# Moving the genre columns, two additions and one matmul between engines in a mixture-of-experts kernel

### What is the reference?

```python
var = jnp.mean(x * x, axis=-1, keepdims=True)
xn = rms_w * (x * jax.lax.rsqrt(var + EPS))
gate = xn @ wg_W + wg_b + (genre_embed @ gg_W + gg_b)
gate_w = jax.nn.softmax(gate, axis=-1)
topk_w, topk_i = jax.lax.top_k(gate_w, TOP_K)
cw = jnp.sum(jax.nn.one_hot(topk_i, E, dtype=x.dtype) * topk_w[..., None], axis=-2)
h1 = jax.nn.relu(jnp.einsum('bsh,ehm->bsem', x, W1) + b1)
h2 = jax.nn.relu(jnp.einsum('bsem,emn->bsen', h1, W2) + b2)
out_e = jnp.einsum('bsen,enh->bseh', h2, W3) + b3
return jnp.einsum('bseh,bse->bsh', out_e, cw)
...
x_q = (x.astype(jnp.float32) / s_in).astype(jnp.float8_e4m3fn)
k_q = (kernel.astype(jnp.float32) / s_k).astype(jnp.float8_e4m3fn)
y = jnp.dot(x_q.astype(jnp.float32), k_q.astype(jnp.float32), preferred_element_type=jnp.float32)
return y * (s_in * s_k)
```

### What was edited?

The copies of the condition into `genre_lhs` go from VectorE to ScalarE, with a semaphore of their own. `h1_low(2)` on VectorE stands ahead of the second `choose`. The warm-up tile shrinks from 512 to 128 columns, read four times over by a broadcast. In the first unit's first layer, one product of the second output moves behind the last product of the first output. GpSimd adds bias and residual of the second half's first piece; VectorE keeps those of the second piece. The order of the two stores is unchanged.

```diff
-        warm = sb("warm", [P, N], BF16)
+        warm = sb("warm", [P, P], BF16)
...
-                sp.wait_ge(y_out_ready[h], n)
+                if n == 1 and h == 1:
+                    sp.wait_ge(pool_out_ready, 1)
+                else:
+                    sp.wait_ge(y_out_ready[h], 1)
...
+            y_part, x_part, bias = out_parts(*PIECES[1][:3])
+            pool.wait_ge(ffn_bias_loaded, 16)
+            pool.wait_ge(y_bf_ready[1], 1)
+            link(pool.tensor_tensor(y_part, y_part, bias, ALU.add))
+            pool.tensor_tensor(x_part, x_part, y_part, ALU.add).then_inc(pool_out_ready, 1)
...
+            act.wait_ge(consts_ready, 2)
+            act.wait_ge(cond_loaded, 16)
+            for b in range(B):
+                act.activation(genre_lhs[0:G, b * PB:(b + 1) * PB], condT[:, b:b + 1].to_broadcast([G, PB]), ACT.Copy)\
+                    .then_inc(genre_lhs_ready, 1)
             high_part(1, 0)
...
-            dve.wait_ge(consts_ready, 2)
-            dve.wait_ge(genre_loaded, 64)
-            for b in range(B):
-                dve.tensor_copy(genre_lhs[0:G, b * PB:(b + 1) * PB], condT[:, b:b + 1].to_broadcast([G, PB]))\
-                    .then_inc(genre_lhs_ready, 1)
-
...
             h2_low(0)
+            h1_low(2)
             choose(rest, second, chosen2)
             link(dve.tensor_tensor(chosen1[:, :, :], chosen1[:, :, :], chosen2[:, :, :], ALU.add))
             dve.wait_ge(prob_ready, 1)
             link(dve.reduce_sum(prob_sum[:, :], prob[:, :, :], AX.X))
-            h1_low(2)
...
-            for h, c0, c1, n in PIECES[1:]:
+            for h, c0, c1, n in PIECES[2:]:
...
+            wide = warm[:, :].unsqueeze(1).to_broadcast([P, HT, P])
             for _ in range(WARM_UP):
-                pe.matmul(z1[1][:, :], warm[:, 0:P], warm[:, :], start=True, stop=True)
+                pe.matmul(z1[1][:, :].rearrange("p (t q) -> p t q", q=P), warm[:, :], wide, start=True, stop=True)
...
-                for m in range(MT):
-                    hi, lo = (w[0][:, 0, 0, m * P:(m + 1) * P] for w in (w_hi, w_lo))
-                    pe.matmul(z1[m][:, :], hi, x_hi[:, 0, :], start=True, stop=False)
-                    pe.matmul(z1[m][:, :], lo, x_hi[:, 0, :], start=False, stop=False)
+                cols = [slice(m * P, (m + 1) * P) for m in range(MT)]
+                pe.matmul(z1[0][:, :], w_hi[0][:, 0, 0, cols[0]], x_hi[:, 0, :], start=True, stop=False)
+                pe.matmul(z1[0][:, :], w_lo[0][:, 0, 0, cols[0]], x_hi[:, 0, :], start=False, stop=False)
+                pe.matmul(z1[1][:, :], w_hi[0][:, 0, 0, cols[1]], x_hi[:, 0, :], start=True, stop=False)
                 pe.wait_ge(bias_loaded, 48)
...
                 pe.wait_ge(x_lo_ready, 1)
-                for m in range(MT):
-                    pe.matmul(z1[m][:, :], w_hi[0][:, 0, 0, m * P:(m + 1) * P], x_lo[:, 0, :], start=False, stop=True)\
-                        .then_inc(z1_ready, 1)
+                pe.matmul(z1[0][:, :], w_hi[0][:, 0, 0, cols[0]], x_lo[:, 0, :], start=False, stop=True).then_inc(z1_ready, 1)
+                pe.matmul(z1[1][:, :], w_lo[0][:, 0, 0, cols[1]], x_hi[:, 0, :], start=False, stop=False)
+                pe.matmul(z1[1][:, :], w_hi[0][:, 0, 0, cols[1]], x_lo[:, 0, :], start=False, stop=True).then_inc(z1_ready, 1)
```

More of the change, by code:

```diff
@@ L192, in adaln_ffn @@
         gate_w_loaded = sem("gate_w_loaded")
+        cond_loaded = sem("cond_loaded")
         genre_loaded = sem("genre_loaded")
@@ L261, in adaln_ffn @@
         y_out_ready = [sem("y_out_ready0"), sem("y_out_ready1")]
+        pool_out_ready = sem("pool_out_ready")
         first_biased = sem("first_biased")
@@ L339, in _ @@
                 pool.memset(order[:, :, e:e + 1], float(E - e)).then_inc(consts_ready, 1)
-            pool.dma_start(condT[:, :], cond.rearrange("b g -> g b"), allow_slow_non_contiguous=True).then_inc(genre_loaded, 16)
+            pool.dma_start(condT[:, :], cond.rearrange("b g -> g b"), allow_slow_non_contiguous=True).then_inc(cond_loaded, 16)
             pool.dma_start(genre_rhs[0:G, :], gg_W).then_inc(genre_loaded, 16)
@@ L893, in _ @@
             pe.wait_ge(genre_lhs_ready, 2)
+            pe.wait_ge(genre_loaded, 48)
             pe.matmul(misc[1][:, 0:E], genre_lhs[:, :], genre_rhs[:, :], start=True, stop=True).then_inc(gate_bias_ps, 1)
@@ L977, in _ @@
             for _ in range(FILL):
-                pe.matmul(z2[0][:, :], warm[:, 0:P], warm[:, :], start=True, stop=True)
+                pe.matmul(z2[0][:, :].rearrange("p (t q) -> p t q", q=P), warm[:, :], wide, start=True, stop=True)
             pe.wait_ge(mixed, U - 1)
```

### Where does the old version spend its time?

The page is one execution under the profiler, slowest core; times in us unless marked ns, Lnnn a source line. Parts: engine busy times, 40 slices in busy tenths (PEclk is TensorE's granted clock), DMA queues, the critical chain, the costliest instruction groups (busy, mean ns, idle before and its releaser), DMA issues.

```text
span 108.4 us, 1468 instructions
## 1 busy us (share of the span) xinstructions
PE 102.1 (94%) x456; PEld 78.9 (73%) x457; DVE 85.3 (79%) x129; ACT 83.2 (77%) x115; POOL 67.7 (62%) x93
## 2 busy tenths in 40 slices
PE   5999999899999999999999999999999999999750
PEld 2666887587888888878788888787888878878420
DVE  1669999993444749999999989666699999889941
ACT  4359989986979888888888888888867999862170
POOL 6935691079999999999999999889980000000000
PEclk9999999999999999999999999999999999999999
DMA  1677213101199754553089100000000000200002
GB/s 64 199 211 197 90 48 106 39 0 48 36 289 358 256 206 106 186 183 96 10 208 352 68 0 0 0 0 0 6 0 0 0 0 0 97 0 0 0 0 97
DMA packets 8534, 9.64 MB, mean 89 GB/s; under 512 B 1640, under 2 KB 7120, under 8 KB 8528
## 3 DMA queue, kind: packets, MB, share of 16 engines
q1 hardware_dynamic: 8256, 9.43, 28.0%
q10 hardware_dynamic: 144, 0.13, 0.4%
q0 software_dynamic: 128, 0.00, 0.1%
HBM read 9.01 MB, written 0.56 MB: 88 GB/s over the span
## 4 chain that ended last, share of the span: by engine, by line
PE 91%; DVE 5%; issue 1%; ACT 1%; DVEq 0%
PE z L837 12%; PE z L839 12%; PE z L838 12%; PE z L808 6%; PE z L809 6%; PE z L812 6%; PE y L872 3%; PE y L874 3%; PE y L873 3%; PE misc L872 3%; PE misc L874 3%; PE misc L873 3%; PE z L793 3%; PE z L852 2%; PE misc L798 2%; PE z L853 2%
## 5 line engine op out<-in xcount | busy, mean ns | idle before, releaser
L348 POOL TENSOR_TENSOR w_lo<-w_raw,w_hi 128x256 fp32r<-128x256 f32 (+1 forms) x23 | 30.1, 1312 | 4.1 <-ACT w_hi L425 2.6
L541 DVE TENSOR_TENSOR h_lo<-h,h_hi 128x1024 fp32r<-128x1024 f32 x16 | 22.7, 1422 | 6.9 <-ACT h_hi L435 6.8
L442 ACT ACTIVATE h<-z,bias_cols 128x512 f32<-128x512 f32 x30 | 20.1, 680 | 5.3 <-PE z L839 4.7
L432 ACT ACTIVATE h<-z,bias_cols 128x512 f32<-128x512 f32 x32 | 20.8, 686 | 4.4 <-PE z L812 3.8
L547 DVE TENSOR_TENSOR h_lo<-h,h_hi 128x1024 fp32r<-128x1024 f32 x15 | 20.1, 1341 | 4.9 <-ACT h_hi L450 4.8
L837 PE MATMUL z<-h_hi,w_hi 128*128 128x512 f32 x56 | 22.2, 396 | 0.4 <-issue 0.4
L839 PE MATMUL z<-h_lo,w_hi 128*128 128x512 f32 x56 | 22.2, 397 | 0.0
L358 POOL CAST w_hi<-w_raw 128x256 fp32r<-128x256 f32 (+1 forms) x19 | 18.6, 981 | 5.7 <-DVE cw L647 5.7
L838 PE MATMUL z<-h_hi,w_lo 128*128 128x512 f32 x56 | 22.2, 396 | 0.0
L435 ACT ACTIVATE h_hi<-h 128x1024 fp32r<-128x1024 f32 x16 | 17.0, 1062 | 0.5
L450 ACT ACTIVATE h_hi<-h 128x1024 fp32r<-128x1024 f32 x15 | 15.9, 1061 | 0.4
(11 more groups left out here) (183 smaller groups left out, 161.5 us busy)
## 6 DMA issues: line engine op xcount, KB each, us to landing
cw_bc<-cw_rows SPq DMA_DIRECT2D x8, 512.0 KB, 5.0
w_raw<-in_L_cond_W_dram SPq DMA_DIRECT2D x8, 256.0 KB, 3.0
w_raw<-in_L_cond_W_dram SPq DMA_DIRECT2D x15, 128.0 KB, 2.7
x_tok<-in_x_dram SPq DMA_DIRECT2D x2, 256.0 KB, 3.1
out_dram<-x_tok SPq DMA_DIRECT2D x1, 256.0 KB, 2.0
out_dram<-x_tok SPq DMA_DIRECT2D x2, 128.0 KB, 1.7
w_raw<-in_L_cond_W_dram ACTq DMA_DIRECT2D x1, 128.0 KB, 3.2
bias_rows<-in_L_cond_b_dram SPq DMA_DIRECT2D x2, 8.0 KB
```

The source lines that it names most:

```text
L348: pool.tensor_tensor(w_lo[l][:, e % SLOTS, :, :], w_raw[l][:, e % 2, :, :], w_hi[l][:, e % SLOTS, :, :].bitcast(F32), ALU.subtract).then_i ...
L432: act.activation(h1[:, slot, m, :], z1[m][:, :], ACT.Relu, bias=bias_col(1, e, m)).then_inc(h1_ready, 1)
L442: act.activation(h2[:, slot, m, :], z2[m][:, :], ACT.Relu, bias=bias_col(2, e, m)).then_inc(h2_ready, 1)
L541: dve.tensor_tensor(h1_lo[:, slot, :, :], h1[:, slot, :, :], h1_hi[:, slot, :, :].bitcast(F32), ALU.subtract).then_inc(h1_lo_ready, 1)
```

### What were the times without the change?

| | before |
|---|---|
| median of 3 runs | 111.08 us (110.91 to 111.1) |
| the profiled execution, its own time | 110.18 us |
| its span | 108.4 us |
| TensorE matmuls busy | 102.1 us, 94% |
| VectorE busy | 85.3 us, 79% |
| ScalarE busy | 83.2 us, 77% |
| GpSimd busy | 67.7 us, 62%, the last of it at 81.3 us |
| share of the chain that ended last | TensorE 91%, VectorE 5%, ScalarE 1%, issue 1% |
| longest wait of a matmul between 20 and 99 us | 0.4 us, once, at line 837 |

### What was expected?

The prediction took TensorE to bound the kernel from its first matmul to 99 us. Minus 0.55, minus 0.15 and plus 0.7 us summed to nothing, giving 111.05 us, between 110.5 and 111.7.

### Faster or slower?

Run time went up by 1.2%.

The changed kernel took 112.09 us (median of 4 runs, 111.73 to 112.69), the kernel before 111.0 us beside it (4 runs, 109.93 to 111.1): ratio 1.0117, 95% interval 1.0064 to 1.0171. It was slower in these runs, where about no change was forecast.

The account below looks back on a forecast made before the run.

Parts of the forecast that it names:

- the rest of the head: Before and around the first layer: smaller memset, genre copies off VectorE and reordered first layer together give minus 0.15 us.
- the tail: At the end: GpSimd's bias and residual for piece one end at 106.4 us, delaying both ordered stores; plus 0.7 us.
- the smaller memset starts the warm-up sooner: At the kernel's start: the memset, 0.27 us before, shrinks and the warm-up starts some 0.15 us sooner.
- The pause at 21 us: TensorE's wait for VectorE's low part behind the gate's second choice goes when that subtraction moves ahead; minus 0.55 us.
- As TensorE finds no other wait up to 99 us, all of this reaches the end: After the removed pause: TensorE meets no further wait before 99 us, so the full 0.55 us shortens the kernel.
- nearly dense: In the head: TensorE's stream has few gaps, so earlier warm-up, moved copies and reordering give only 0.15 us.
- The feared price: Slower case in the tail: GpSimd's additions take 1.11 us each beside VectorE; tail pays 1.35 us, total about 111.7 us.

### Why was the prediction wrong?

The prediction summed three terms to nothing: minus 0.55 us for VectorE's low part `h1_low(2)` ahead of the gate's second choice, minus 0.15 us for the rest of the head, plus 0.7 us for the tail. 111.05 us was forecast, and 112.09 us measured. What failed is that the head was only credited with gains. It left out a start that differs from run to run, put at nothing, and that GpSimd's supply of weights could bound TensorE. The two don't weigh alike.

**The main cause of the measured 1.1 us is that all four runs of the changed kernel fell into an upper group of spans; like for like, the edits account for only some 0.3 us.** The spans of nearly every kernel here fall into two groups, whose medians are 1.2 us (kernel before) and 1.7 us (changed kernel) apart, and these four lay in the upper one, at 109.9 to 110.9 us. The same kernel run again 12 times took 110.66 us against 110.55 us, ratio 1.0008 (0.9964 to 1.0053), with 7 of 12 spans at 108.4 to 108.9 us. The first four runs lay 1.43 us above this repeat, and those of the kernel before 0.45 us above their own repeat, which with the 0.11 us makes the 1.09 us, by arithmetic alone. Two traces of the changed kernel, one of each group, show what a high run is made of. In the high one the input landed at 4.44 us and TensorE ran 512 columns in 0.42 us (the 1.2 GHz level) until about 7.8 us; in the low one it landed at 4.11 us and TensorE ran them in 0.23 us (near 2.4 GHz) by 6.3 us. That costs 0.33 and 0.76 us, together the 1.1 us between their spans: the gate's first matmul starts at 8.95 against 7.86 us, and from there both traces take 90.17 us to the last unit's third layer. The profile's granted clock reads 1.00 in both stretches, so it is the distance between the starts that shows the level. That the other high runs are made of the same is argued from this one trace; no other high run was traced.

Why a run is a high one stays open. The late pace alone doesn't do it: the kernel before and the changed kernel with the old tile started their matmuls 0.43 us apart up to about 6.7 us in their traces, which are of low runs; the input had landed there at 3.75 and 3.78 us, so it may take a late input and a late pace together. Idle time of TensorE ahead of the input doesn't explain the late pace either: six traces with 0.40 to 0.65 us of it, and six warm-up matmuls each, had the full pace by the second product of the first layer, and the two just named, with none, had not; the high one had 0.83 us. The change may have a part in it, as its warm-up tile of 128 columns lets the warm-up end 0.2 us sooner. With that tile and six warm-up matmuls 18 of 40 runs were high, with eight matmuls or with the old tile 0 of 24, and the kernel with the old tile stood at 110.58 us, ratio 1.0001 (0.9964 to 1.0038). But the counts are of different chips: on one, where kernels of both kinds ran, it was 9 of 24 with the short tile and 11 of 35 with the old one, on another 5 of 12 and 4 of 33. So whether the step "the smaller memset starts the warm-up sooner", counted as a small gain, is a loss in many runs is suggested and not shown. The Trainium skill, page "TensorE: Matmul & The Clock Gate", section "Part 1: The HAM clock gate", states that one kernel may run a different number of its first matmuls at the low clock from run to run; the two traces of the unaltered kernel agree, with starts 0.42 us apart at 7.34 us in one and 0.23 us apart at 6.33 us in the other.

**The pause at 21 us, minus 0.55 us: the step that failed most plainly.** "As TensorE finds no other wait up to 99 us, all of this reaches the end" was wrong. Moved alone on the kernel before, the low part brought 0.1 us in the lower group (108.3 against 108.4 us; ratio 0.9976, 0.9941 to 1.001). TensorE left the pause behind (the matmul after it started at 21.17 in place of 21.76 us) and met a new wait at 59.57 us, for the first-layer weights of expert 7 that GpSimd splits. The profile gives the wait 0.35 us; by the distance between starts, 0.75 in place of 0.23 us, it cost 0.5 us. In the kernel before these were ready at 58.54 us for a matmul at 59.71 us, a reserve of 1.2 us that no list of waits shows. The early place used it up twice over: TensorE came 0.6 us sooner, and GpSimd's stream up to that point grew from 36.2 to 37.2 us with the same 32 instructions. Within the changed kernel the early place is a plain loss. There the genre copies have left VectorE, and with the low part put back behind the choice no pause came back, since VectorE was done at 20.46 us for a matmul at 20.75 us. The early place makes VectorE wait 0.69 us for ScalarE's high part. Counted from the first transpose, GpSimd starts at 17.66 us where TensorE has full pace and the early place, and at 16.75 us with the low part put back. Putting it back brought the lower group from 108.7 to 107.9 us, and the stretch from the gate's first matmul to the last unit's third layer from 90.17 to 89.53 us. That supply is the cause is shown by the kernel whose GpSimd made less of two experts' low parts: the wait was gone, the same stretch took 89.56 us and the group stood at 108.1 us.

**The rest of the head, minus 0.15 us: mis-sized.** With the early place undone the new head takes 92.71 us from the first transpose to the last unit's third layer, the old head 93.69 us, both at full pace (with the old head, in the trace in which only the tail was changed): 1.0 us less. Only 0.1 us of this stands by the gate's first matmul, and 0.7 us comes between it and the matmul at 21 us, 0.36 us of it the pause itself (0.59 in place of 0.23 us between two starts). TensorE's stream was called nearly dense, but in the old head at full pace the genre copies take VectorE 1.08 us, TensorE waits 0.18 us for VectorE's `logitsT`, and part of the pause at 21 us comes from the same delay. How much of it belongs to the genre copies and how much to the reordered first layer was not taken apart.

**The tail, plus 0.7 us: right, and measured at 0.6 us.** The two GpSimd additions took 0.67 us each, and the last store went out behind them. On the kernel before alone it moved the lower group from 108.4 to 109.0 us. The feared price, GpSimd held up by VectorE to 1.11 us for each addition, went the other way: VectorE's residual took 0.84 us beside GpSimd's in place of 0.42 us, and as the stores go out in order this cost little. The Trainium skill, page "SBUF — State Buffer", section "Who interferes with whom", states that a VectorE instruction with two inputs in SBUF and a GpSimd one that reads SBUF block each other, the later one waiting; the trace agrees, since VectorE's started 0.1 us after GpSimd's and ended 0.27 us after it.

So like for like the change is worth plus 0.6 us in the tail, minus 1.0 us in the head and plus 0.6 us (by the traces) to 0.8 us (by the groups) for the early low part, and 0.3 us more span is measured between the lower groups (108.7 against 108.4 us). The forecast of about no change was near that by luck: a gain of 0.55 us counted for a step that costs 0.6 us, and 0.15 us for a head that gives 1.0 us.

### What carries over to other kernels?

Before counting a removed pause as a gain, look for the next engine that feeds the bound one and take its reserve, the time from when each tile is ready to when it is used: here GpSimd had 1.2 us in hand and no wait to show for it. After moving work off an engine, look again at reorderings meant for that engine, since the pause may be gone already. And when spans fall into groups, compare within a group, and count the runs in each on the same chip: the upper group of the unaltered kernel before held 3 of 23 runs on one chip and 9 of 25 on another, and four runs of the changed kernel all fell into it, so four are too few.

### What was not expected of the hardware?

- One kernel, unaltered, reached the gate's first matmul at 8.95 us in one run and at 7.86 us in another, and the difference stayed to the end.
- Traces in which TensorE idled 0.40 to 0.65 us behind six warm-up matmuls had the full pace sooner than two in which it didn't idle (512 columns in 0.23 us from about 6.0 to 6.3 us on, against 0.43 us up to about 6.7 us).
- The granted clock read 1.00 while 512 columns took 0.42 to 0.43 us, in the first 8 us of both kernels' traces.
- The first input landed between 3.75 and 4.44 us, with its DMA issued at 0.73 us each time.
- The time of an execution exceeds its span by 1.8 to 2.9 us: at a span of 108.4 us the kernel before took from 110.17 to 111.31 us. The 12 repeated runs of the changed kernel stayed at 1.8 us.
- GpSimd has the same work on the later weights in each kernel but the lightened one, yet up to expert 7's low part it needs 36.2 or 37.2 us. One subtraction on 128x256 took 0.74 us in most places where none of VectorE's low-part subtractions ran beside it, and about 1.6 us beside one of them.
